# Graph attention with residual and layer norm: sums turned by transpositions, row means and variances by ScalarE

**Profiler page.** One profiled execution on the slowest core, in us unless ns is written; L12 is line 12 of the kernel. 1 busy time (PEld: TensorE's weight loads), 2 busy tenths in 40 slices (PEclk: granted clock), 3 DMA queues, 4 the chain that ended last, 5 costly groups with the idle time before them and its releaser, 6 DMA issues.

```text
span 949.4 us, 8409 instructions
## 1 busy us (share of the span) xinstructions
PE 927.5 (98%) x2516; PEld 455.0 (48%) x2516; DVE 911.7 (96%) x1626; ACT 509.4 (54%) x246; POOL 70.8 (7%) x111
## 2 busy tenths in 40 slices
PE   8799999999999999999999999999999999999996
PEld 7434444444444444444444444444444444444785
DVE  4899999999999999999999999999999999999994
ACT  3665466463737556374664646465463746546340
POOL 4630000000000000000000000000010000000000
PEclk9899999999999999999999999999999999999998
DMA  9999999999999999999999999999999999999800
GB/s 265 312 347 349 343 271 345 268 352 302 312 346 277 347 263 352 293 310 347 260 346 267 346 308 305 342 268 346 266 346 304 302 347 261 346 271 337 269 12 15
DMA packets 276516, 281.63 MB, mean 297 GB/s; under 512 B 10080, under 2 KB 272736, under 8 KB 276464
## 3 DMA queue, kind: packets, MB, share of 16 engines
q1 hardware_dynamic: 136736, 136.53, 50.2%
q10 hardware_dynamic: 136192, 135.55, 49.6%
q0 software_dynamic: 3536, 8.95, 2.8%
HBM read 276.76 MB, written 4.23 MB: 296 GB/s over the span
## 4 chain that ended last, share of the span: by engine, by line
PE 93%; DVE 3%; DMA 2%; SPq 1%; issue 1%; ACT 0%; ACTq 0%; DVEq 0%
PE acc L917 85%; PE acc L926 3%; PE proj L926 3%; DMA adj_sb<-in_adj_dram 2%; DVE pt L666 2%; PE turned L943 2%; SPq L288 1%; DVE mask_t L639 0%; DVE whv L589 0%; ACTq L300 0%; DVE y L687 0%; PE proj L876 0%; DVE mask_t L645 0%; DVE stats L695 0%; SPq L305 0%
## 5 line engine op out<-in xcount | busy, mean ns | idle before, releaser
L917 PE MATMUL acc<-pt,whv 128*128 128x512 f32 x1920 | 832.1, 595 | 4.9 <-DVE pt L666 4.7
L666 DVE SCALAR_TENSOR_TENSOR pt<-rho,q,mask_t 128x512 f32<-128x512 f32 x1024 | 705.9, 741 | 7.7 <-PE acc L917 6.6
L917 PEld LDWEIGHTS acc<-pt,whv 128*128 128x128 f32 x1920 | 364.6, 191 | 460.0 <-issue 373.5
L442 ACT ACTIVATE mask_sb<-adj_sb 128x4096 uint8<-128x4096 int32 x127 | 455.9, 3610 | 161.1 <-DVE mask_t L639 118.7
L639 DVE STREAM_TRANSPOSE mask_t<-mask_sb 128x512 uint32<-128x512 uint32 x256 | 179.3, 701 | 0.0
L500 ACT ACTIVATE std<-mv,eps_sb 128x4 f32<-128x4 f32 (+1 forms) x17 | 5.1, 297 | 187.4 <-DVE mv L701 187.4
L406 POOL DMA_DIRECT2D out_dram<-o_sb x60 | 29.6, 499 | 526.6 <-ACT o_sb L508 526.4
L926 PE MATMUL proj<-pt,whv 128*128 128x256 f32 x128 | 37.1, 380 | 0.0
L926 PE MATMUL acc<-pt,whv 128*128 128x256 f32 x128 | 36.9, 379 | 0.0
L508 ACT ACTIVATE o_sb<-y,shift,rstd 128x128 f32<-128x128 f32 x61 | 25.2, 483 | 21.0 <-DVE shift L711 21.0
L399 POOL DMA_DIRECT2D rho<-rho_dram x15 | 8.6, 572 | 272.8 <-DVE pt L666 267.8
(11 more groups left out here) (80 smaller groups left out, 119.8 us busy)
## 6 DMA issues: line engine op xcount, KB each, us to landing
adj_sb<-in_adj_dram ACTq DMA_DIRECT2D x256, 512.0 KB, 13.9
adj_sb<-in_adj_dram SPq DMA_DIRECT2D x256, 512.0 KB, 13.1
rho<-rho_dram POOLq DMA_DIRECT2D x15, 256.0 KB, 6.3
out_dram<-o_sb POOLq DMA_DIRECT2D x60, 64.0 KB, 5.3
x_sb<-in_x_dram SPq DMA_DIRECT2D x16, 128.0 KB, 11.2
x_sb<-in_x_dram ACTq DMA_DIRECT2D x8, 128.0 KB, 9.3
x_sb<-in_x_dram POOLq DMA_DIRECT2D x8, 128.0 KB, 8.5
out_dram<-o_sb SPq DMA_DIRECT2D x6, 32.0 KB, 1.9
```

The costliest lines, as they stand in the source:

```text
L442: nc.scalar.activation(words, bits, ACT.Relu, scale=MASK_SCALE).then_inc(mask_ready, 1)
L666: nc.vector.scalar_tensor_tensor(out=pt[:, n % PR, :], in0=rho[:, g % 2, :], scalar=q[:, t:t + 1], in1=mask_bytes[w % MT][:, :, k], op0=AL ...
L917: nc.tensor.matmul(acc[g % 2][:, :], whv[:, t, 0:D], pt[:, n % PR, :], start=t == 0, stop=t == RT - 1).then_inc(pt_used, 1)
```

**Old kernel.**

| what | value |
|---|---|
| median of 3 runs | 951.7 us (951.58 to 952.12) |
| the profiled execution, its own time | 951.23 us |
| its span in the trace | 949.4 us |
| TensorE matmuls, busy | 927.5 us (98%) |
| VectorE, busy | 911.7 us (96%) |
| ScalarE, busy | 509.4 us (54%) |
| mean rate of the DMA queues | 297 GB/s |

**Task.**

```python
Wh = x @ W
e_src = Wh @ a[:d_out]
e_dst = Wh @ a[d_out:]
e = leaky_relu(e_src[:, None] + e_dst[None, :], 0.2)
mask = (adj > 0) | eye(N)
alpha = softmax(where(mask, e, NEG_INF), axis=1)
h = alpha @ Wh
y = x + h
out = (y - mean(y)) / sqrt(var(y) + 1e-5)     # over the 128 features of a row
```

**Modification.**

`turn_sums` transposes the sums against the identity, in place of a product with the matrix `turn`, which also worked out feature 127 (minus the sum of the other 127) and moved the denominator. Feature 127 now holds the denominator after the transposition. VectorE's `clear_denominators` is gone; `invert_denominators` reads PSUM; `add_residual` works 127 features and accumulates each row's sum; a new `last_feature` gets feature 127 as the row sum of `x` less that sum. ScalarE takes the row means of `x` (`mean_x`, negated, one group per group) and, for all but the last group, the variances (`variances`, Square with an accumulator) in place of VectorE's `row_stats` and `row_variances`. The VectorE steps after the root move from tiles 34 and 35 to 40 and 41.

```diff
@@ scalar
+            def mean_x(g):
+                if g > 0:
+                    act.wait_ge(x_neg_ready, g)
+                for a in range(K):
+                    last = nc.scalar.activation(square[:, a, :], x_sb[:, g, a, :], ACT.Copy, scale=-1.0 / D,
+                                                accum_out=x_neg[:, g, a:a + 1])
+                last.then_inc(x_neg_ready, 1)
+
+            def variances(g):
+                act.wait_ge(y_ready, g + 1)
+                act.wait_ge(x_neg_ready, g + 1)
+                for a in range(K):
+                    last = nc.scalar.activation(square[:, a, :], y[:, a, :], ACT.Square, bias=x_neg[:, g, a:a + 1],
+                                                accum_out=var[:, a:a + 1])
+                last.then_inc(var_ready, 1)
...
+                if p < NG - 1:
+                    nc.scalar.activation(std[:, :], var[:, :], ACT.Sqrt, scale=1.0 / D,
+                                         bias=eps_sb[:, :]).then_inc(std_ready, 1)
...
                 elif g > 0 and c == 3:
                     take_sums(g - 1)
+                elif c == 5:
+                    mean_x(g)
                 elif g > 0 and c == 4:
+                    variances(g - 1)
                     std_of(g - 1)
@@ vector
-            nc.vector.tensor_copy(turn[:, 0:FD], ident[:, 0:FD])
-            nc.vector.tensor_scalar(turn[:, FD:D], ident[:, FD:D], 1.0, None, ALU.subtract)
-            nc.vector.tensor_copy(turn[:, D:D + 1], ident[:, FD:D]).then_inc(turn_ready, 1)
...
-            def clear_denominators(p):
+            def invert_denominators(p):
                 tiles = tiles_of(p)
                 dve.wait_ge(turned_ready, p + 1)
-                nc.vector.tensor_scalar(den[:, span_of(p)].rearrange("p (b u) -> p b u", u=2),
-                                        turned_tiles[:, tiles[0] // 2:(tiles[-1] + 1) // 2, :, D], TINY, None,
-                                        ALU.max).then_inc(den_ready, 1)
...
+                nc.vector.reciprocal(rden[:, span_of(p)].rearrange("p (b u) -> p b u", u=2),
+                                     turned_tiles[:, tiles[0] // 2:(tiles[-1] + 1) // 2, :, FD]).then_inc(rden_ready, 1)
...
-                    last = nc.vector.scalar_tensor_tensor(out=y[:, a, :], in0=turned_tiles[:, a // 2, a % 2, 0:D],
-                                                          scalar=rden[:, a:a + 1], in1=x_sb[:, g, a, :],
-                                                          op0=ALU.mult, op1=ALU.add)
-                last.then_inc(y_ready, 1)
+                    last = nc.vector.scalar_tensor_tensor(out=y[:, a, 0:FD], in0=turned_tiles[:, a // 2, a % 2, 0:FD],
+                                                          scalar=rden[:, a:a + 1], in1=x_sb[:, g, a, 0:FD],
+                                                          op0=ALU.mult, op1=ALU.add, accum_out=y_sum[:, a:a + 1])
+                last.then_inc(y_most_ready, 1)
+
+            def last_feature(p):
+                g = group_of(p)
+                dve.wait_ge(x_neg_ready, g + 1)
+                dve.wait_ge(y_most_ready, p + 1)
+                nc.vector.scalar_tensor_tensor(out=y[:, span_of(p), FD], in0=x_neg[:, g, span_of(p)], scalar=-float(D),
+                                               in1=y_sum[:, span_of(p)], op0=ALU.mult, op1=ALU.subtract
+                                               ).then_inc(y_ready, 1)
...
                 elif g > 0 and t == 20:
-                    clear_denominators(g - 1)
+                    invert_denominators(g - 1)
                 elif g > 0 and t == 21:
-                    invert_denominators(g - 1)
+                    add_residual(g - 1)
                 elif g > 0 and t == 22:
-                    add_residual(g - 1)
-                elif g > 0 and t == 23:
-                    row_stats(g - 1)
-                elif g > 0 and t == 24:
-                    row_variances(g - 1)
-                elif g > 0 and t == 34:
+                    last_feature(g - 1)
+                elif g > 0 and t == 40:
                     invert_std(g - 1)
-                elif g > 0 and t == 35:
+                elif g > 0 and t == 41:
                     shifts(g - 1)
...
             for p in range(NG - 1, PARTS):
-                clear_denominators(p)
                 invert_denominators(p)
                 add_residual(p)
+                last_feature(p)
                 row_stats(p)
                 row_variances(p)
@@ tensor, turn_sums
-                    last = nc.tensor.matmul(turned_tiles[:, a // 2, a % 2, 0:D + 1], ht[:, a * P:(a + 1) * P],
-                                            turn[:, :], start=True, stop=True)
+                    last = nc.tensor.transpose(turned_tiles[:, a // 2, a % 2, 0:P], ht[:, a * P:(a + 1) * P], ident[:, :])
```

More of the change, by code:

```diff
@@ L97, in gat_resnorm_kernel @@
         ident = sb("ident", [P, P], fp32)
-        turn = sb("turn", [P, D + 1], fp32)
+        x_neg = sb("x_neg", [P, NG, K], fp32)
+        square = sb("square", [P, K, D], fp32)
+        var = sb("var", [P, K], fp32)
+        y_sum = sb("y_sum", [P, K], fp32)
         w_sb = sb("w_sb", [P, D], fp32)
@@ L117, in gat_resnorm_kernel @@
         shift2 = sb("shift2", [P, 1], fp32)
-        den = sb("den", [P, K], fp32)
         rden = sb("rden", [P, K], fp32)
@@ L183, in gat_resnorm_kernel @@
         eye_ready = sem("eye_ready")
-        turn_ready = sem("turn_ready")
+        x_neg_ready = sem("x_neg_ready")
+        y_most_ready = sem("y_most_ready")
         consts_ready = sem("consts_ready")
@@ L227, in gat_resnorm_kernel @@
         turned_ready = sem("turned_ready")
-        den_ready = sem("den_ready")
         rden_ready = sem("rden_ready")
@@ L496, in take_last_sums @@
                 nc.scalar.copy(ht[:, columns], last_ps[half][:, columns]).then_inc(ht_ready, 1)
+            def mean_x(g):
[12 more added lines that the diff above has]
+                last.then_inc(var_ready, 1)
             def std_of(p):
                 act.wait_ge(var_ready, p + 1)
-                nc.scalar.activation(std[:, span_of(p)], mv[:, span_of(p), 1], ACT.Sqrt,
-                                     bias=eps_sb[:, :]).then_inc(std_ready, 1)
+                if p < NG - 1:
+                    nc.scalar.activation(std[:, :], var[:, :], ACT.Sqrt, scale=1.0 / D,
+                                         bias=eps_sb[:, :]).then_inc(std_ready, 1)
+                else:
+                    nc.scalar.activation(std[:, span_of(p)], mv[:, span_of(p), 1], ACT.Sqrt,
+                                         bias=eps_sb[:, :]).then_inc(std_ready, 1)
             def normalise(p, tiles):
@@ L668, in numerators @@
                                                ).then_inc(pt_ready, 1)
-            def clear_denominators(p):
+            def invert_denominators(p):
                 tiles = tiles_of(p)
                 dve.wait_ge(turned_ready, p + 1)
-                nc.vector.tensor_scalar(den[:, span_of(p)].rearrange("p (b u) -> p b u", u=2),
-                                        turned_tiles[:, tiles[0] // 2:(tiles[-1] + 1) // 2, :, D], TINY, None,
-                                        ALU.max).then_inc(den_ready, 1)
-            def invert_denominators(p):
-                dve.wait_ge(den_ready, p + 1)
-                nc.vector.reciprocal(rden[:, span_of(p)], den[:, span_of(p)]).then_inc(rden_ready, 1)
+                nc.vector.reciprocal(rden[:, span_of(p)].rearrange("p (b u) -> p b u", u=2),
+                                     turned_tiles[:, tiles[0] // 2:(tiles[-1] + 1) // 2, :, FD]).then_inc(rden_ready, 1)
             def add_residual(p):
@@ L698, in row_variances @@
             def row_variances(p):
-                dve.wait_ge(stats_ready, p + 1)
+                dve.wait_ge(stats_ready, p - NG + 2)
                 for a in tiles_of(p):
@@ L709, in shifts @@
                 dve.wait_ge(inv_ready, p + 1)
[L710 to L713, removed]
+                nc.vector.tensor_tensor(shift[:, span_of(p)], x_neg[:, group_of(p), span_of(p)], rstd[:, span_of(p)],
+                                        ALU.mult).then_inc(rstd_ready, 1)
             transpose_mask(0)
@@ L742, in _ @@
                 elif g > 0 and t == 20:
-                    clear_denominators(g - 1)
+                    invert_denominators(g - 1)
                 elif g > 0 and t == 21:
-                    invert_denominators(g - 1)
+                    add_residual(g - 1)
                 elif g > 0 and t == 22:
-                    add_residual(g - 1)
-                elif g > 0 and t == 23:
-                    row_stats(g - 1)
-                elif g > 0 and t == 24:
-                    row_variances(g - 1)
-                elif g > 0 and t == 34:
+                    last_feature(g - 1)
+                elif g > 0 and t == 40:
                     invert_std(g - 1)
-                elif g > 0 and t == 35:
+                elif g > 0 and t == 41:
                     shifts(g - 1)
-                elif g == LOOK and t == 40:
```

(2 more changed lines are left out.)

**After the run.** The kernel now needs 8.2% more time.

The changed kernel takes 1030.49 us (1025.13 to 1033.29, 4 runs) against 951.73 us: a ratio of 1.082, interval 1.0775 to 1.0865. It is 8.2% slower where 0.7% faster was forecast. Kernels that fall behind TensorE's pace, as this one does, scatter by some per cent from run to run, so only differences of several per cent are read from those.

What follows compares the result with a forecast made beforehand. The prediction took TensorE as the bound: 951.7 us less 6.7 us for turning in 15 groups and 0.2 us for the first half of the last group gives 944.8 us, range 943.5 to 948.0.

Steps and rivals of the forecast that it cites:

- TensorE as the bound: From about 60 us to the tail: the chain is TensorE alone, 54.93 us of sums and 0.89 us of turning a group.
- four transpositions in 0.44 us: Turning on TensorE: replaces eight passes of 0.89 us, saving 0.45 us a group, 6.7 us over 15 groups.
- VectorE shorter by more than that: VectorE in each group: loses about 1.2 us, gains about 0.5 us, net sheds some 0.8 us, more than TensorE.
- ScalarE's added 4 us a group: ScalarE in each group: eight small activations, some 4 us, against about 12 us of idle time a group.
- a later normalisation that delays one mask: ScalarE's masks: one is delayed by some 5 us and still ends a few us before VectorE wants it.
- The sum: Whole kernel: 951.7 us less 6.7 us and 0.2 us gives 944.8 us.
- The step that took ScalarE's idle time as free: ScalarE ahead of the roots: 187.4 us idle, about 12 us a group, has room for the added activations.
- The rival that was named: ScalarE, held until tile 41, delivers masks and slots late; VectorE waits over 1 us a group; about 957 us, chance 0.05.

Runs made afterwards that it cites:

- the first four experiments: Changed kernel: SyncE's half held, 944.24 us; two steps back at tiles 34/35, 1017.25; ScalarE's loads ahead of interludes, 1012.0. Kernel before: steps alone at 40/41, 1059.73.

**Why the prediction was wrong.**

The prediction had TensorE as the bound; four transpositions in 0.44 us in place of eight matmul passes in 0.89 us; VectorE shorter by more than that; ScalarE's added 4 us a group hidden in its idle time; and a later normalisation that delays one mask which still ends in time. The sum was 944.8 us.

**What held.** In the changed kernel the first groups run in 55.37 us instead of 55.83 us, and the turning takes 0.44 us. With only one edit more, SyncE's half of each `adj` slot held until ScalarE issues its own half, the changed kernel takes 944.24 us (ratio to the kernel before 0.9925, interval 0.9908 to 0.9943). So the sum was right to 0.6 us, in a kernel with a wait that the prediction didn't have. ScalarE's added work was put at some 4 us a group and took 2.8 us (its busy time rose from 509.4 to 554.9 us). Nor were masks late at first: from 60 to 387 us of the changed kernel VectorE was busy for 325.06 of 327 us.

**What failed.** The step that took ScalarE's idle time as free. It looked at ScalarE as a worker, whose masks end before VectorE wants them, and not as the issuer of half of the loads. Its program puts these issues behind each wait for VectorE. The idle 187.4 us ahead of the roots that the prediction counted as room is time in which it issues none of its half of the DMA traffic. The prediction never worked out the rate that the loads need: 16.8 MB of `adj` in 55.4 us is 303 GB/s, and the 40 slices on the page of before lie between 260 and 352 GB/s while it loads, 297 GB/s on average. There was little room.

**The main cause.** ScalarE's half of the loads falls out of step with SyncE's half, and out of step the two queues move too few bytes for the pace. Side by side they moved 347 GB/s in the kernel before, and one almost alone 208 GB/s, at the same busy share of the DMA engines. The lead of SyncE's queue, 59 to 172 packets of 1 KB in the mean of a group of the kernel before, grows in the changed kernel from 228 packets to 538 and more, and the share of bytes that move side by side (packet counts of the two queues within a tenth, in windows of 2 us) falls from 0.82 to 0.54. The waits for loads ahead of the masks grow from 5.9 to 13.8 us a group up to 440 us. From 500 to 950 us the rate is 261 GB/s, and a group takes some 67 us (ScalarE's copies of the sums at 701.44 and 768.93 us). In that stretch each queue always had more than one load issued and not yet landed, and the DMA engines were full, so the loads weren't missing, they moved slowly. DMA's share of the chain goes from 2% to 42%. Three runs show that the lost step is the cause and not the lateness of masks or loads: holding SyncE's half back, so that half of the loads leave later, takes the changed kernel from 1030.49 to 944.24 us; moving VectorE's two steps after the root from tiles 34 and 35 to 40 and 41 in the kernel before, with no other work changed, takes it from 951.8 to 1059.73 us; and with the halves held in step the same move costs nothing (950.74 us, ratio 0.9994, interval 0.9983 to 1.0006).

**Which part of the change sets it off.** More than one. The move of the two steps breaks the kernel before by itself. Undone in the changed kernel it leaves 1017.25 us, so the rest of the change also suffices; that this is the variances and row means on ScalarE is likely and not shown. The kernel before was a small step from this edge.

**The rival that was named.** ScalarE held until tile 41, with masks and slots too late, was given 957 us and a chance of 0.05. It pointed at the right engine, but it priced a delay that each group pays once. What came instead grows from group to group, as the lead shows. A likely circle, argued from the traces: packets get slower, the issue of one of ScalarE's loads grows (from 0.91 us in the median of the kernel before to 3.68 us after 500 us of the changed one), ScalarE gets later, and the halves drift further apart. The queues don't get fuller in it: 4.8 loads of 512 KB are outstanding on average after 500 us, 6.0 in the kernel before and 6.0 in the changed kernel with the halves in step. Issuing ScalarE's loads ahead of its variances, row means and normalisation kept the lead small and still took 1012.0 us: ScalarE then stood for 12.96 us behind its own issues in a group late in the run. How much of the loss such holding makes is not shown. With the halves in step ScalarE issues as many loads and nothing is lost, and with all four quarters issued by SyncE, so that ScalarE issues none, the one queue moves 214 GB/s and the time is 1319.28 us.

The Trainium skill, page "DMA: Bandwidth & Descriptors", section "Rules for kernel authors", says that spreading DMAs over several issuing engines doesn't help bandwidth, since all run on the same 16 DMA engines. By that rule the prediction's silence on who issues the loads would have been harmless. This case's runs differ: 214 GB/s with one queue against up to 347 GB/s with two evenly loaded ones, for these loads of 1 KB pieces, and the measurement decides.

**What stays open.** Why a packet takes 51 ns with the queues side by side and 65 to 88 ns otherwise. Evenness isn't all of it: late in the changed kernel there are stretches of even counts with SyncE's queue 500 to 600 packets ahead, at 260 GB/s and 65 ns, and in the kernel before some with a like lead at 334 GB/s and 51 ns. A small lead isn't enough either, as the 1012.0 us show. No run here tells which of addresses, slots or order makes the difference.

**What to carry to other kernels.**

An engine that issues loads is never idle for free: before giving it work or a wait, ask which transfers stand behind it in its program, and compare the rate that the pace needs with the best and the worst rate on the page. Where two engines each issue half of one buffer, tie the two issues together with a semaphore; in the changed kernel that one wait was worth 86 us. A DMA busy share of 100% says nothing about the rate, so read the GB/s row beside it, and beside that the split by queue.

**What the runs showed of the hardware.**

- One queue of 1 KB pieces moved 208 to 214 GB/s, two evenly loaded ones up to 347 GB/s (330 on average in the kernel before, 298 in the changed one), with the DMA engines shown as full in all cases.
- Issuing a load of 512 KB held ScalarE's sequencer for 0.59 us where all its earlier loads had landed, for 3.18 us in the median where three to four were outstanding (both in the kernel before), and for up to 7.1 us in the changed kernel. Work behind it waits.
- The pace was an edge, not a slope: VectorE steps of 0.3 us moved by six tiles cost 108 us. Of seven runs of the kernel before made beside the first four experiments, six took 950.6 to 952.8 us and one 1084.66 us; whether that one fell out of step isn't known, as it left no trace.
